# Row maxima by transfer into a ring of four transposed Q tiles, denominators in four column tiles

**Trace summary.** One profiled execution on the slowest core, in us unless ns is written; L12 is line 12 of the kernel. 1 busy time (PEld: TensorE's weight loads), 2 busy tenths in 40 slices (PEclk: granted clock), 3 DMA queues, 4 the chain that ended last, 5 costly groups with the idle time before them and its releaser, 6 DMA issues.

```text
span 1057.8 us, 17367 instructions
## 1 busy us (share of the span) xinstructions
PE 952.7 (90%) x4894; PEld 526.4 (50%) x4895; DVE 700.5 (66%) x986; ACT 454.9 (43%) x650; POOL 672.0 (64%) x372
## 2 busy tenths in 40 slices
PE   4775697999989999999999999999999999998776
PEld 3554586778877777333333333333333333332666
DVE  5848764455536665576766676766767676777887
ACT  2541122222223222556555565656565555655221
POOL 2539168134530001688988898989889898988643
PEclk9988899899989999999999999999999999999888
DMA  6898435133351112321203110222112221114665
GB/s 213 227 270 287 150 130 184 55 109 109 121 155 43 40 41 55 90 71 36 70 27 100 45 60 30 64 87 58 49 35 69 76 64 30 60 46 118 184 189 155
DMA packets 140912, 105.82 MB, mean 100 GB/s; under 512 B 36672, under 2 KB 130880, under 8 KB 140352
## 3 DMA queue, kind: packets, MB, share of 16 engines
q1 hardware_dynamic: 124768, 75.52, 24.6%
q10 hardware_dynamic: 11360, 15.08, 4.2%
q0 software_dynamic: 4736, 14.68, 4.2%
HBM read 57.28 MB, written 41.94 MB: 94 GB/s over the span
## 4 chain that ended last, share of the span: by engine, by line
PE 66%; DVE 10%; issue 7%; DMA 7%; POOL 4%; ACT 3%; SPq 2%; ACTq 0%; POOLq 0%; DVEq 0%
PE ps L1256 21%; PE ps_s L1248 8%; PE ps_f L1239 8%; PE ps L1133 7%; PE ps_f L1112 6%; PE ps L1213 5%; POOL xd L486 3%; ACT big L704 3%; PE ps_s L1112 3%; DMA wrk<-yd 2%; PE ps L1208 2%; PE ps L1203 2%; DMA xt_in<-xd 2%; DMA kd<-wrk 2%; PE ps_f L1119 2%
## 5 line engine op out<-in xcount | busy, mean ns | idle before, releaser
L947 DVE TENSOR_REDUCE mpart<-ps_f 128x2 f32<-128x1024 f32 x256 | 301.8, 1219 | 143.0 <-PE ps_f L1239 121.6
L704 ACT ACTIVATE big<-ps_s 128x1024 f32<-128x1024 f32 x256 | 262.2, 1024 | 188.5 <-PE ps_s L1248 188.3
L529 POOL TENSOR_TENSOR big<-big 128x1024 f32<-128x1024 f32 x128 | 299.1, 2376 | 0.6
L1256 PE MATMUL ps<-big,mid 128*64 128x512 f32 x1032 | 278.3, 618 | 0.8 <-DVE wrk L813 0.6
L539 POOL TENSOR_TENSOR big<-big 128x1024 f32<-128x1024 f32 x64 | 151.2, 2363 | 64.0 <-ACT big L704 64.0
L1248 PE MATMUL ps_s<-QT_r,KT_r 64*128 64x512 f32 x512 | 117.2, 449 | 8.1 <-ACT big L704 8.1
L1239 PE MATMUL ps_f<-KT_r,QT_r 64*128 64x512 f32 x512 | 95.8, 445 | 2.9 <-DVE mpart L947 2.9
L1239 PEld LDWEIGHTS ps_f<-KT_r,QT_r 64*128 64x128 f32 x512 | 39.1, 184 | 107.7 <-DVE mpart L947 69.5
L1256 PEld LDWEIGHTS ps<-big,mid 128*64 128x64 f32 x1032 | 51.0, 134 | 77.6 <-issue 75.8
L1248 PEld LDWEIGHTS ps_s<-QT_r,KT_r 64*128 64x128 f32 x512 | 49.0, 184 | 80.3 <-issue 75.5
L1112 PE MATMUL ps_f<-big_r,xT_hi 128*128 x232 | 76.8, 412 | 0.0
(11 more groups left out here) (161 smaller groups left out, 1426.8 us busy)
## 6 DMA issues: line engine op xcount, KB each, us to landing
mid<-qd SPq DMA_DIRECT2D x36, 256.0 KB, 2.9
cd<-big SPq DMA_DIRECT2D x33, 256.0 KB, 2.1
qd<-wrk SPq DMA_DIRECT2D x16, 512.0 KB, 3.3
big<-cd SPq DMA_DIRECT2D x16, 512.0 KB, 5.7
yd<-wrk SPq DMA_DIRECT2D x55, 128.0 KB, 1.7
mid<-kd SPq DMA_DIRECT2D x20, 256.0 KB, 4.0
xt_in<-xd SPq DMA_DIRECT2D x39, 128.0 KB, 2.1
big<-L_ffn_expert_gate_up ACTq DMA_DIRECT2D x4, 1024.0 KB, 8.6
```

What stands on the lines that cost most here:

```text
L529: nc.gpsimd.tensor_tensor(o, o, probs[:, kt, :, :], ALU.add).then_inc(t_add, 1)
L704: nc.scalar.activation(probs[:, kt, :, :], ps_s[:, :].rearrange("p (h q) -> p h q", h=2), ACT.Exp, scale=SCALE).then_inc(t_e, 1)
L947: V.tensor_reduce(mpart[:, lu % 2, 4 * qt + 2 * e:4 * qt + 2 * e + 2], ps_f[e][:, :].rearrange("p (c k) -> p c k", c=2), AX.X, ALU.max).th ...
L1256: last = mm(ps_ctx[e * DV:(e + 1) * DV, :], v_nat[:, g2, kt, :], probs[:, kt, e, :], start=start, stop=stop)
```

**Timings so far.**

- median of 3 executions: 1060.38 us (1059.96 to 1061.63)
- profiled execution, its own time: 1059.72 us
- span of the profile: 1057.8 us
- TensorE matmul busy: 952.7 us (90%)
- VectorE busy: 700.5 us (66%)
- GpSimd busy: 672.0 us (64%)
- ScalarE busy: 454.9 us (43%)
- from 500 to 900 us (attention), TensorE / VectorE / GpSimd / ScalarE busy: 391.1 / 280.1 / 349.7 / 233.3 us
- one unit of the loop (from DEN at 725.41 us to DEN at 742.00 us): 16.59 us

**Task.**

```python
xn = _layernorm(x)
# attention: 16 query heads in 4 groups, RoPE on q and k
scores = jnp.einsum('bkgqd,bkld->bkgql', qg, k) / D_K ** 0.5
probs = jax.nn.softmax(scores, axis=-1)
ctx = jnp.einsum('bkgql,bkle->bkgqe', probs, v)
attn = ctx.transpose(...).reshape(B, L, N_HEADS * D_V) @ W_out + b_out
# experts: a base expert for each token, and the best 2 of 8
ffn = sum(comb[:, e:e + 1] * (_silu_mul(xn @ expert_gate_up[e]) @ expert_down[e]) for e in range(8))
ffn = ffn + _silu_mul(xn @ base_gate_up) @ base_down
return x + attn + ffn
```

**Patch.** The second transpose T2 is dropped. The transposed Q tiles form one ring of four that serves both passes, and the negated maxima are written by VectorE into a small tile, stored to DRAM as 1024 separate numbers, and loaded from there into two rows of the transposed Q (`send_max`, on SyncE's queue). The second pass waits for these loads. SyncE waits for the last of them before the loads of the output projection. The denominators are computed in four tiles of 32 columns and 256 queries instead of two of 64 columns and 512 queries; VectorE's transpose of them is half as wide, and eight reciprocals on 32 partitions replace one on 128. The interleaving of the first fills of pass one into the expert tiles begins two tiles later.

```diff
-TAIL = 16
+TAIL = 14
+        md = nc.dram_tensor("md", (2, 2 * QT, P), F32, kind="Internal").ap()
-        QT1 = QTs[:, 0:2, :]
-        QT2 = QTs[:, 2:4, :]
+        negm = sb("negm", [P, 2, 2, QT])
-        PRO = [(-3, "T1"), (-3, "K0"), (-3, "K1"), (-2, "T1"), (-1, "T1"), (-1, "T2")]
+        PRO = [(-3, "T1"), (-3, "K0"), (-3, "K1"), (-2, "T1"), (-1, "T1")]
-            BODY += [(lu, n) for n in sorted(["T1", "T2", "DEN"] + k, key=lambda n: SLOT[n])]
+            BODY += [(lu, n) for n in sorted(["T1", "DEN"] + k, key=lambda n: SLOT[n])]
+            def send_max(it, lu):
+                v = lu + 2
+                sp.wait_ge(t_negm, at(it, v, 1, 1))
+                sp.dma_start(md[v % 2].rearrange("c p -> p c"), negm[:, v % 2, :, :].rearrange("p e t -> p (e t)"),
+                             allow_slow_non_contiguous=True).then_inc(t_ms[v % 2], 16)
+                sp.wait_ge(t_ms[v % 2], 16 * (v // 2 + 1) if it is None else it * 64 + 16 * (v // 2 + 1))
+                for e in range(2):
+                    row = e * ST + MCOL
+                    sp.dma_start(QTs[row:row + 1, v % 4, :].bitcast(F32),
+                                 md[v % 2, e * QT:(e + 1) * QT, :].rearrange("(o t) p -> o (t p)", o=1)).then_inc(t_mx[v % 2], 16)
+            send_max(None, -2)
             for n in (NF - 4, NF - 3, NF - 2, NF - 1):
                 store_y(n, n % 2)
             for h in range(2):
                 sp.wait_ge(f_ys[h], YS_ALL[h])
+            send_max(None, -1)
...
                     sp.wait_ge(t_nrm, at(it, lu, 1, 3))
                     sp.dma_start(cd[ds(at(it, lu, 1) * P, P), :], ctx_nrm[:, lu % 2, :]).then_inc(t_cst[lu % 2], 16)
+                    send_max(it, lu)
...
+            for h in range(2):
+                sp.wait_ge(t_mx[h], 32 * (UNITS // 2 + 1))
             xo = x.rearrange("b (t p) d -> (b t) p d", p=P)
             def load_ctx(t):
...
             def negmax(it, lu):
                 dve.wait_ge(t_red, at(it, lu + 2, 16, 16))
-                V.tensor_reduce(q_nat[:, (lu + 2) % 4, :, :].rearrange("p t (e c) -> p t e c", e=2)[:, :, :, MCOL].bitcast(F32R),
+                if it is not None:
+                    dve.wait_ge(t_mx[lu % 2], it * 128 + 32 * (lu // 2 + 1))
+                V.tensor_reduce(negm[:, lu % 2, :, :].rearrange("p e t -> p t e").bitcast(F32R),
...
             def invert(it, lu):
                 dve.wait_ge(t_misc, misc_index(it, lu, "DEN") + 1)
-                V.transpose(den_t, ps_misc).then_inc(t_dt, 1)
+                V.transpose(den_t[:, 0:QH // 2], ps_misc[:, 0:QH // 2]).then_inc(t_dt, 1)
                 dve.wait_ge(t_dt, at(it, lu, 1, 1))
-                V.reciprocal(rden_t[:, :], den_t[:, ::32]).then_inc(t_rd, 1)
-                dve.wait_ge(t_rd, at(it, lu, 1, 1))
+                for e in range(2):
+                    for half in range(2):
+                        for r in range(2):
+                            src, dst = 32 * (2 * e + half), 32 * (2 * e + r)
+                            V.reciprocal(rden_t[dst:dst + 32, 8 * half:8 * half + 8],
+                                         den_t[src:src + 32, 0:QH // 2:32]).then_inc(t_rd, 1)
+                dve.wait_ge(t_rd, at(it, lu, 8, 8))
                 V.transpose(ps_misc.rearrange("p (b j) -> p b j", j=32),
                             rden_t[:, :].unsqueeze(2).to_broadcast([P, QH // 32, 32])).then_inc(t_rb, 1)
...
-                elif name == "T2":
-                    v = lu + 1
-                    pe.wait_ge(t_negm, at(it, v, 1, 1))
-                    for j in range(QT):
-                        last = tr(ps_misc[:, j * P:(j + 1) * P], q_nat[:, v % 4, j, :], ident)
                 elif name == "DEN":
                     pe.wait_ge(t_add, at(it, lu, 6, 6))
                     for a in range(2):
                         for e in range(2):
-                            last = mm(ps_misc[e * DV:(e + 1) * DV, :], ones[:, 0:DV], acc[:, (lu - 1) % 2, a, e, :],
-                                      start=a == 0, stop=a == 1)
+                            for half in range(2):
+                                row = 32 * (2 * e + half)
+                                last = mm(ps_misc[row:row + 32, 0:QH // 2], ones[:, 0:32],
+                                          acc[:, (lu - 1) % 2, a, e, half * (QH // 2):(half + 1) * (QH // 2)],
+                                          start=a == 0, stop=a == 1)
...
             def scores(it, lu, kt):
                 pe.wait_ge(t_e, at(it, lu, 8, kt + 2))
                 if kt == 0:
-                    pe.wait_ge(t_miscev, before_unit(it, lu))
+                    pe.wait_ge(t_mx[lu % 2], it * 128 + 32 * (lu // 2 + 1))
                 g2 = lu // 4 % 2
                 for e in range(2):
                     last = mm(ps_s[:, e * 512:(e + 1) * 512], KT[e * ST:(e + 1) * ST, g2, kt * P:(kt + 1) * P],
-                              QT2[e * ST:(e + 1) * ST, lu % 2, :], start=True, stop=True)
+                              QTs[e * ST:(e + 1) * ST, lu % 4, :], start=True, stop=True)
                 last.then_inc(t_s, 1)
```

More of the change, by code:

```diff
@@ L213, in build @@
         t_p1, t_red, t_negm = sem("t_pass1_in_psum"), sem("t_pass1_reduced"), sem("t_negmax_ready")
+        t_ms = [sem(f"t_negmax_stored{i}") for i in range(2)]
+        t_mx = [sem(f"t_negmax_in_row{i}") for i in range(2)]
         t_s, t_e, t_pv = sem("t_scores_in_psum"), sem("t_exp_done"), sem("t_pv_done")
@@ L227, in build @@
         o_st = [sem(f"o_stored{i}") for i in range(2)]
-        PRO = [(-3, "T1"), (-3, "K0"), (-3, "K1"), (-2, "T1"), (-1, "T1"), (-1, "T2")]
-        SLOT = {"K0": 0, "K1": 0, "T1": 1, "DEN": 3, "T2": 5}
+        PRO = [(-3, "T1"), (-3, "K0"), (-3, "K1"), (-2, "T1"), (-1, "T1")]
+        SLOT = {"K0": 0, "K1": 0, "T1": 1, "DEN": 3}
         BODY = []
@@ L250, in before_unit @@
                 return it * len(BODY) + len(PRO)
-            return misc_index(it, lu - 1, "T2") + 1
+            return misc_index(it, lu - 1, "T1") + 1
         def misc_of(lu, slot):
@@ L669, in ev_misc @@
                 if name == "T1":
-                    dst = QT1[:, (lu + 3) % 2, :]
-                elif name == "T2":
-                    dst = QT2[:, (lu + 1) % 2, :]
+                    dst = QTs[:, (lu + 3) % 4, :]
                 else:
@@ L1226, in fill @@
                     pe.wait_ge(t_miscev, before_unit(None, lu))
-                mm(ps_misc, QT1[e * ST:(e + 1) * ST, lu % 2, qt * P:(qt + 1) * P],
+                mm(ps_misc, QTs[e * ST:(e + 1) * ST, (lu + 2) % 4, qt * P:(qt + 1) * P],
                    KT[e * ST:(e + 1) * ST, (lu + 2) // 4 % 2, kc * 512:(kc + 1) * 512], start=True, stop=True).then_inc(t_p1, 1)
@@ L1238, in fill_all @@
                             pe.wait_ge(t_red, at(it, lu + 2, 16, 4 * qt - 2 + 2 * e))
-                        mm(ps_f[e][:, kc * 512:(kc + 1) * 512], QT1[e * ST:(e + 1) * ST, lu % 2, qt * P:(qt + 1) * P],
+                        mm(ps_f[e][:, kc * 512:(kc + 1) * 512], QTs[e * ST:(e + 1) * ST, (lu + 2) % 4, qt * P:(qt + 1) * P],
                            KT[e * ST:(e + 1) * ST, g2, kc * 512:(kc + 1) * 512], start=True, stop=True).then_inc(t_p1, 1)
```

**After the run.** New time over old: 1.0557, so slower.

The changed kernel takes 1119.62 us (median of 4 executions, 1115.55 to 1124.31) against 1060.64 us before: 1.0557 times as long, 95% interval 1.0514 to 1.0599. The profiled execution took 1124.31 us, its span is 1122.4 us, and that of before 1057.8 us. So 64.6 us are to be found between the two traces (59.0 us between the medians; the profiled execution was the slowest of the four).

The account below looks back on a forecast made before the run. The prediction took a ring of TensorE's order, VectorE's pass-one maxima and the denominators' inversion to bound the loop. From 1060.4 us, less 8 us over 32 units, plus 6 us at the loop's end, it forecast 1058 us, between 1040 and 1080 us.

Parts of the forecast that it names:

- The chain that was named: Attention loop: TensorE's order, VectorE's pass-one maxima and the denominators' inversion bind each 16.6 us unit, up to its third quad.
- TensorE's savings: Attention loop: four transposes leave TensorE and its denominators take less time, but the larger saving there turns into waiting.
- 0.14 to 0.24 us: Each unit's chain to the third quad: 0.56 + 0.27 - 0.69 = 0.14 us shorter, perhaps 0.1 us more; 32 units give about 8 us.
- The term that was mis-sized: VectorE's inversion in each unit: eight reciprocals of some 0.20 us, overlapping by 0.10 us, take 0.94 us, 0.69 us more.
- strongest way to the slower side: Eight reciprocals without overlap: 1.6 us, every unit 0.4 us longer, about 1080 us; no own chance given, slower overall 0.42.
- The step that failed: End of the loop: the store of the maxima and its two loads take about 2 us each, by the smallest transfers.
- the end of the loop: After the last maxima: context loads come behind the store and its two loads; 6 us counted as added time.
- The denominators fell: TensorE's denominators in each unit, packed into four column tiles: from 1.89 us to about 0.95 us.
- the narrower transpose: VectorE's first transpose of the denominators, half as wide: saves about 0.27 of its 0.72 us in each unit.
- loads that come 10 us late: Context loads at the loop's end, behind a store and two loads: 10 us late, 6 us counted since later tiles await VectorE.

**Why the prediction was wrong.**

The forecast was 1058 us, about no change; the kernel took 1119.6 us. Two costs are the main cause of the outcome. The larger is the eight reciprocals in each unit: with two in their place alone the kernel took 1072.2 us, 47.5 us less. The other is the store of the maxima as 1024 single numbers: with a store in 128 runs of 32 bytes (the short store, below) alone it took 1094.7 us, 25 us less (one execution). With both taken out together it took 1040.1 us, 1.9% under the kernel before. These kernels, and the one with all eight reciprocals at partition 0 in the table below, leave out that every maximum or every denominator reaches its own query; they price the two costs and cannot take the change's place.

**The chain that was named did decide, and its arithmetic holds.** The prediction said that a unit of the loop is bound by VectorE between the second and the third of its four groups of pass-one matmuls, where the denominators are inverted, so that TensorE's savings turn into waiting and only the length of the inversion counts. Three runs whose loops differ in nothing but the reciprocals give, for the shorter of the two lengths that units have (16.60 us before):

| reciprocals in a unit | us | ordinary unit, us |
|---|---|---|
| eight, 32 x 8, beginning at changing partitions (the change) | 1.78 | 17.15 |
| eight, 32 x 8, all at partition 0 | 0.71 | 16.08 |
| two, 128 x 8 | 0.28 | 15.65 |

Microsecond for microsecond: 1.07 us in the chain (1.78 to 0.71 us) is 1.07 us in the unit, 0.43 us is 0.43 us. At the forecast 0.94 us this line gives 17.15 - (1.78 - 0.94) = 16.31 us, 0.29 us under the 16.60 us of before; forecast were 0.14 to 0.24 us.

**The term that was mis-sized: the eight reciprocals.** They were put at 0.94 us, on the assumption that they overlap by 0.10 us as four short operations at the start of the kernel do. Those spanned all 128 partitions, so all began at partition 0. In the change each of the eight writes another group of 32 partitions than the one before, and each starts only 0.225 us after the last, 0.03 us after that one ended: 1.78 us. With the eight moved to one group they overlapped and took 0.71 us. This is the larger cost. The prediction had named the case, reciprocals that do not overlap, as its strongest way to the slower side, but at 1.6 us for the eight (1.78 us measured) and 1080 us in all; with the eight and the short store the kernel took 1094.7 us, and the cost of the store it missed. The Trainium skill's page "VectorE: DVE Perf Modes" states in "Two Vector instructions with no wait between them" that an instruction is held until all earlier ones have finished when its input or output starts in another quadrant (group of 32 partitions) than the last one's in that memory. Here that makes all of the second to eighth reciprocals held, and the trace agrees: 0.225 us from start to start at changing quadrants, 0.08 us ((0.71 - 0.15) / 7) in one.

**The step that failed: the store of the maxima taken for a small transfer of about 2 us.** 4 KB is little, but the store goes out as 1024 single numbers: the kernel moved 176,417 packets instead of 140,912, and the loads that wait for the store could be issued only 10.5 us after it where the loop turns from its first round to its second (9.9 us in the median of all 34 stores). With the short store it was 2.3 us there (1.4 us in the median), and the kernel took 1094.7 us, 25 us less; with two reciprocals in both kernels the short store is worth 32 us (1072.2 to 1040.1 us). The Trainium skill's page "DMA: Bandwidth & Descriptors", section "Rules for kernel authors", says that a strided last dimension lowers to one descriptor per element; the packet count agrees, since the changed kernel and the one with the store in 128 runs differ by 30,464 packets under 512 B, which is 34 stores times 896 (1024 less 128).

**The place that was overlooked: the round changes of the loop.** The prediction counted the transfers only at the end of the loop (6 us forecast, 20.1 us measured, of which 9.7 us went with the short store). More was lost at the three points where the hardware loop begins a new round. The two units around each of them took 137.1 us in sum instead of 108.7 us; of these 28.4 us, 21.5 us went with the store in 128 runs, and the 6.9 us that stayed lie at the first of the three alone (43.5 us instead of 36.2 us). There the copy of the gathered rows stands behind the store in SyncE's queue, and GpSimd waits some 15 us for it; with the short store it waited 7 us, which cost nothing at the second and third. At the first, TensorE also waits 3.5 and 6.3 us for nothing that the profile shows; with the short store it was 3.5 and 0.3 us. Taking away SyncE's wait for the store, while the store stays as it is, helps little: with the wait deferred by a unit and the copy put ahead of the store the kernel took 1114.5 us. GpSimd no longer waited for the copy, but TensorE (6.0 and 5.2 us) and VectorE (4.6 and 5.0 us) had waits that the profile does not explain, the round changes still summed to 135.0 us, and the context loads issued right behind the store still brought their first data 5 us later than before.

**What was right.** The denominators fell to 1.07 us (0.95 us forecast), the narrower transpose to 0.44 us (0.45 us forecast), and TensorE's saving of 8.5 us of busy time was no gain by itself. With the short store and two reciprocals the end of the kernel is 6.6 us longer than before (98.4 us from the last denominators of the loop, against 91.8 us), near the 6 us forecast. That closeness is in part luck: the forecast took loads that come 10 us late, of which 6 us count; in that run they came 7.2 us later against the last maxima (3.4 us behind them instead of 3.7 us ahead), and nearly all of it counted.

**What stays open.** What the engines wait for at the round changes, where the profile names nothing ("issue"), is not shown by a run. VectorE has such a wait of 2.9 us at each of the three in the kernel before too, so that one is no cost of the change; TensorE has none there. The changed programs are longer, and one of their queues for instructions moved 27 packets of 16 KB instead of 18. In the changed kernel's trace nine of them start between 564.89 and 701.72 us, from the first round change on and within the second round; the kernel before moved none in that queue between 549.07 and 997.79 us, which is behind its loop. One of them, at 569.79 us, took 3.8 us with the single numbers in flight, and 1.2 us with the short store. A fetch of instructions that comes with the longer program, and that the store holds up, would fit both waits of TensorE; that is argued, not shown.

**What to carry to other kernels.**

Price a short operation by its start-to-start time in the trace, and take that from operations with the same partitions: splitting one operation into several that begin at different groups of 32 partitions cost here more than the full duration of each (0.225 us from start to start for 0.195 us). Price a transfer by the runs that its access pattern makes, not by its bytes, and look for what stands behind it in its queue and for what the engines do while it is in flight, above all where a hardware loop turns round. When a chain bounds a loop, the time moves with the chain's operations, here one to one, so measure that chain's terms first and leave the freed engine out of the sum.

**What the runs showed of the hardware that was not expected.**

- Eight reciprocals of 32 x 8 took 1.78 us when they moved between groups of 32 partitions and 0.71 us when they all began at partition 0.
- The store of 1024 single numbers is long without being busy. In the transfers of the window from 1003.0 to 1014.6 us of the changed kernel, one store's, each slice of the first line is 0.29 us and shows how busy the transfer engines were in tenths; the last slices belong to GpSimd's gather:

```profile
DMA  0005730000000000000000000000000000009746
...
q1 hardware_dynamic: 1040, 0.00, 4.0%
```

  The 1040 packets of SyncE's queue are recorded within some 0.9 us, then that queue's records show nothing for about 9 us, until the loads that waited for the store are issued.
- TensorE's granted clock over 500 to 600 us was 1.00 in the kernel before and 0.93 in the changed one. At the first round change it fell to 0.50, the lower of its two levels (1.2 instead of 2.4 GHz), at about 570 us, after TensorE had waited 3.50 us, and stayed there through the next wait of 6.25 us to about 583 us; two scores matmuls took 0.79 us instead of 0.50 us in that stretch.
